# A recurrent attention and FFN kernel: keys first in the first stage, vector steps that lag, and the first three loop bodies in written-out orders

## The chip, the cores and the metric

The kernel runs on one core of a Trainium2 chip, in one launch. The metric is the device time of that launch in microseconds (us). A run is timed several times and its median is compared; one further execution is profiled, and the rows below are from that one.

## The reference

For 16 sequences of 256 tokens with 128 channels, the residual stream goes through a layer norm, a recurrent layer and a small FFN whose weights and activations are rounded to 4-bit blocks of 16. Cut to what matters:

```python
ctrl = xn @ W_ctrl + b_ctrl                 # update, angle, candidate, q, k, v, alpha, beta, gate
q, k, v = (silu(causal_conv4(t)) for t in (q_in, k_in, v_in)); q, k = unit_norm(q), unit_norm(k)   # per head of 8
def step(vec, St):                          # 256 of them, one after the other
    rot     = rotate(vec @ W_block, angle)  # pairs of channels
    vec_new = u * rot + (1 - u) * c         # the "vector" state, 128 a sequence
    delta   = v - St^T k                    # the "matrix" state: 16 heads of 8 x 8
    S_new   = alpha * St + beta * outer(k, delta)
    read    = S_new^T q
out = (concat(rmsnorm(read), rmsnorm(vec)) @ W_out + b_out) * sigmoid(gate)
# beside it: down(silu(gate(xq)) * up(xq)) on fp4-rounded operands; both meet the residual in the output
```

## The kernel before, in words

The 256 steps are cut into NC = 8 chunks of CT = 32 steps; a chunk is written `ch` and numbered c, its neighbours `prv`, `nxt`, `nxt2`, `nxt3`. Each engine has its own hand-written program: `before()` (the first stage, which sets up weights and the first chunk), `body(ch, c)` for each of the 8 chunks, and `after()`. The engines meet through counting semaphores, so every engine works strictly in the order in which its lines stand.

Six kinds of work belong to a chunk. **Projection**: PE transposes the normed tokens (`transpose_xn`), ACT copies them (`copy_xnt`, to XC and XNT), PE multiplies by four shifted tap weights each for q, k and v (`project` with tap columns, 8 instructions each) and by plain columns for angle, candidate, update gate and alpha/beta, two PSUM banks PJ in turn; ACT takes each bank out (`evac_qkv`, `evac_ang`, `evac_cand`, `evac_gates`). `angle_round`, `angle_rest` (Pool), `sine` (ACT) and `rotate` (PE) make the rotation terms. **Relayout**: the results lie with channels on partitions, and the recurrence wants (sequence, head) on partitions, so SP stores them to a scratch in HBM and loads them into LB (`store_qk`, `load_qk`, `store_v`, `load_v`, `store_rest`, `load_rest`). The first chunk's q and k (`relay_qk`) and its rotation terms (`relay_rest`) go straight from SBUF to SBUF, one DMA a sequence, split over the queues of SP and ACT. **Norms**: ACT squares q and k in LB (`squares`, to SQ), PE sums (`sumsq`, into GATE_B), ACT takes the root (`norms_sqrt`, to sr), DVE inverts (`inv_norms`). `prepb_norm` and `prepb_pair` (Pool; DVE for the first chunk), with `pair_dots` (DVE) between them, ready keys KK, queries Q and values for two steps at once.

**The recurrence** is DVE's: 16 `pair_step`s a chunk, each of two steps of the matrix state S. A pair runs MP (state times key), a reduce to D_B, DT (delta), `fill`, an outer product to D_B, two decays into S, an addition into S; each of these waits for the one before. Between them stand the four halves of two `vec_step`s (VP and its reduce), which carry the vector state. At the place of `fill` DVE does its other work, one piece at a pair: `first_fill` for chunk 0, `middle_fill`, `last_fill`. KB is the chunk's keys, copied into PSUM at pairs 0 and 8.

**Reads**: Pool multiplies all states of the chunk before with the queries (`reads_odd`, `reads_even`, tile PQ), DVE reduces (`reads_reduce`, tile R), then norm and output. **FFN**: rounding of the tokens (`x_scale` on DVE, `x_scaled` and `x_round` on Pool, `x_offset` on ACT), `transpose_xq`, four groups of `gate_up` (PE), `silu_gate` (ACT), `h_mul` (DVE), which free one another; then `h_scale` (DVE), `h_scaled` (Pool), `h_offset` (ACT), `h_round` (Pool) on a tile of 1408 columns, and `down` (PE), with `copy_ht` (ACT) between its four groups.

In a body DVE steps chunk c while the others do the projection of chunk c + 2, the FFN of c and c - 1, and the reads of c - 1. Body c of DVE starts with two waits:

```python
dve.wait_ge(*relaid(lb_in, c))               # rotation terms of this chunk in LB
dve.wait_ge(s["prepb"], PREP * c + PREP)     # keys, values and queries ready
load_keys(ch, 0)                             # the copy to K_B that marks a body's start in the trace
```

## Time and profile before

| | us |
|---|---|
| median of 3 runs | 518.08 (513.6 to 521.62) |
| profiled execution, its own time | 518.36 |
| its span in the trace | 516.6 |
| DVE busy in the span | 450.1 (87%) |
| PE, Pool, ACT busy | 378.2, 362.7, 248.1 |
| first stage, to the first K_B copy on DVE | 50.25 |
| bodies 0 and 1 | 67.2 and 61.3 |
| bodies 2 to 6 | 52.6 to 53.7 each |

The time lies 1.76 us above the span (518.36 less 516.6); what lies around the span is not in the trace. DVE carries the chain of steps, so its idle time is what to look for, and in which stretch it lies: before the first step, or in a body.

### The profile page before, as it was taken

Reading aid. Unit: us, or ns where it says so; the run is one execution under the profiler, and the core shown is the slowest. Engines: PE = TensorE matmul, PEld = TensorE weight load, DVE = VectorE, ACT = ScalarE, POOL = GpSimd, SP = SyncE. Lnnn points to the kernel's source line nnn. Section 1 sums busy time; section 2 is a strip of 40 time slices with the busy share of each in tenths; the row PEclk is TensorE's granted clock in tenths of the full one; section 3 lists DMA queues with packets and bytes.
Section 4 is the critical chain, followed back from the end, with each engine's and each line's share of the span. In section 5 each row is a group of like instructions: output and inputs, shape, how many; then the busy total and the mean of one; then the engine's idle time right before and its main releaser. Section 6 shows DMA issues by size and latency. Waiting matters only on the chain.

```text
span 516.6 us, 6055 instructions
## 1 busy us (share of the span) xinstructions
PE 378.2 (73%) x1313; PEld 227.8 (44%) x1313; DVE 450.1 (87%) x1720; ACT 248.1 (48%) x494; POOL 362.7 (70%) x290
## 2 busy tenths in 40 slices
PE   6978449745986799878987887789878385484635
PEld 2433226324634363736453634464546172253534
DVE  4834938956699999999999999999999999999984
ACT  2364463366249554765486548644564125143232
POOL 2360144828986996689869976998699759923961
PEclk9998868966888589668978898689878555585575
DMA  5165408400742193208440764075407410401233
GB/s 128 39 91 60 89 5 182 89 6 1 166 103 43 34 218 84 41 28 175 115 82 20 166 136 78 0 159 131 89 1 163 92 22 1 102 0 22 56 84 86
DMA packets 152171, 41.16 MB, mean 80 GB/s; under 512 B 135299, under 2 KB 150083, under 8 KB 152134
## 3 DMA queue, kind: packets, MB, share of 16 engines
q1 hardware_dynamic: 149358, 39.92, 37.2%
q10 hardware_dynamic: 2776, 0.85, 1.2%
q8 instruction: 11, 0.18, 0.2%
q14 instruction: 26, 0.21, 0.1%
HBM read 21.36 MB, written 18.09 MB: 76 GB/s over the span
## 4 chain that ended last, share of the span: by engine, by line
DVE 48%; PE 16%; POOL 15%; ACT 8%; issue 6%; DMA 3%; SPq 3%; POOLq 0%; DVEq 0%; ACTq 0%
DVE R L1250 7%; DVE MP L1370 6%; DVE S L1392 5%; DVE D_B L1375 5%; DVE D_B L1382 5%; POOL PQ L578 4%; DVE VP L1333 4%; PE PJ L1599 3%; DVE D_B L1340 3%; PE PJ L1611 3%; DVE S L1400 3%; PE GATE_B L1637 2%; DVE D_B L1183 2%; DMA LB<-ZR 2%; DVE HID L1210 2%
## 5 line engine op out<-in xcount | busy, mean ns | idle before, releaser
L1599 PE MATMUL PJ<-XC,w_tap 128*128 128x512 f32 x192 | 92.0, 625 | 4.2 <-ACT XC L845 3.9
L578 POOL TENSOR_TENSOR PQ<-S,Q 128x2048 f32<-128x2048 f32 (+4 forms) x25 | 73.8, 2975 | 3.5 <-DVE S L1400 3.4
L1599 PEld LDWEIGHTS PJ<-XC,w_tap 128*128 128x128 f32 x192 | 38.1, 201 | 49.4 <-issue 42.9
L1392 DVE SCALAR_TENSOR_TENSOR S<-S,GA,D_B 128x64 f32<-128x64 f32 x256 | 59.2, 272 | 0.0
L1333 DVE TENSOR_TENSOR VP<-LB,D_B 128x48 f32<-128x48 f32 x256 | 57.9, 226 | 0.0
L1370 DVE TENSOR_TENSOR MP<-S,K_B 128x256 f32<-128x256 f32 x128 | 53.6, 419 | 4.1
L1382 DVE TENSOR_TENSOR D_B<-K_B,DT 128x256 f32<-128x256 f32 x128 | 54.1, 423 | 1.4
L1375 DVE TENSOR_REDUCE D_B<-MP 128x32 f32<-128x256 f32 x128 | 53.4, 417 | 0.0
L1340 DVE TENSOR_REDUCE D_B<-VP 128x16 f32<-128x48 f32 x256 | 51.6, 202 | 0.0
L1611 PE MATMUL PJ<-YA,w_rot 128*128 128x512 f32 x32 | 26.1, 964 | 31.3 <-ACT RET L901 29.6
L1666 PE MATMUL UP_B<-w_gu,XQT 128*128 128x352 f32 x64 | 30.4, 560 | 25.0 <-DVE HID L1210 22.1
L532 POOL TENSOR_TENSOR HID<-HID,h_s 128x1408 f32<-128x1408 f32 x8 | 20.7, 2589 | 38.1 <-DVE h_s L1189 38.1
L1250 DVE TENSOR_REDUCE R<-PQ 128x256 f32<-128x2048 f32 (+5 forms) x18 | 38.8, 2154 | 6.8 <-POOL PQ L578 5.5
L1637 PE MATMUL GATE_B<-SQ,ident 128*128 128x128 f32 x128 | 28.3, 411 | 17.8 <-ACT SQ L919 17.8
L538 POOL TENSOR_TENSOR HID<-HM,HID 128x1408 f32<-128x1408 f32 x8 | 25.3, 3167 | 16.8 <-ACT HM L826 16.8
L1400 DVE TENSOR_TENSOR S<-S,D_B 128x128 f32<-128x128 f32 x128 | 36.6, 286 | 0.0
L1637 PEld LDWEIGHTS GATE_B<-SQ,ident 128*128 128x128 f32 x128 | 26.2, 312 | 20.2 <-ACT SQ L919 20.2
L1602 PE MATMUL PJ<-XC,w_all 128*128 128x512 f32 (+1 forms) x64 | 32.5, 604 | 0.6 <-ACT ZV L865 0.6
L1684 PE MATMUL T_B<-ident,HID 128*128 128x128 f32 (+1 forms) x96 | 21.5, 345 | 15.3 <-ACT HQT L957 9.8
L1661 PE MATMUL GATE_B<-w_gu,XQT 128*128 128x352 f32 x64 | 29.9, 554 | 3.7 <-ACT SG L949 3.2
L1696 PE MATMUL O_B<-w_dn,HQT 128*128 128x128 f32 (+1 forms) x192 | 32.4, 318 | 0.0
L949 ACT ACTIVATE SG<-GATE_B 128x352 f32<-128x352 f32 x32 | 14.7, 461 | 35.4 <-PE UP_B L1666 35.3
(234 smaller groups left out, 941.3 us busy)
## 6 DMA issues: line engine op xcount, KB each, us to landing
z_scratch<-ZR SPq DMA_DIRECT2D x7, 768.0 KB, 4.8
LB<-z_scratch SPq DMA_DIRECT2D x7, 768.0 KB, 6.6
OC<-reads_scratch SPq DMA_DIRECT2D x16, 256.0 KB, 3.3
qk_scratch<-ZQ SPq DMA_DIRECT2D x7, 512.0 KB, 3.8
LB<-qk_scratch SPq DMA_DIRECT2D x7, 512.0 KB, 4.5
v_scratch<-ZV SPq DMA_DIRECT2D x8, 256.0 KB, 3.4
LB<-v_scratch SPq DMA_DIRECT2D x8, 256.0 KB, 3.8
reads_scratch<-VH SPq DMA_DIRECT2D x8, 256.0 KB, 3.6
```

The lines of the kernel that those rows point to most:

```text
L578: g.tensor_tensor(PQ[x][:, m0:m1, :, 0:HD].rearrange("q m (h j) i -> q (m h) j i", j=HD), S[:, slot:slot + n].rearrange("q m h j i -> q (m ...
L1250: ins = v.tensor_reduce(R[:, x, m0:m1, :].rearrange("q m l -> q (m l)"), PQ[x][:, m0:m1, :, :].rearrange("q m l i -> q (m l) i"), AX.X, ADD)
L1333: v.tensor_tensor(VP[:, :, :].rearrange("q (g e) f -> q g e f", e=2), LB[p][:, :, 3:6, t].rearrange("q (g e) f -> q g e f", e=2), bcast(VR ...
L1340: v.tensor_reduce(VR[:, slot, :, 0:2], VP[:, :, :].rearrange("q (g e) f -> q g e f", e=2), AX.X, ADD)\
L1370: v.tensor_tensor(MP[:, :, :, :, :], bcast(S[:, slot], 1, 2), bcast(keys[:, 0:2, :].rearrange("q x (h i) -> q x h i", i=HD), 3, HD), MUL). ...
L1375: v.tensor_reduce(PD.rearrange("q l x -> q x l"), MP[:, :, :, :, :].rearrange("q x h j i -> q x (h j) i"), AX.X, ADD).then_inc(s["pred"], 1)
L1382: v.tensor_tensor(OP.rearrange("q x (h j i) -> q x h j i", j=HD, i=HD), bcast(keys[:, 2:4, :].rearrange("q x (h i) -> q x h i", i=HD), 3, HD),
L1392: ins = v.scalar_tensor_tensor(S[:, new, hl].rearrange("q j i -> q (j i)"), S[:, slot, hl].rearrange("q j i -> q (j i)"), GA[p][:, hl, m:m ...
L1400: v.tensor_tensor(S[:, new].rearrange("q h j i -> q (h j i)"), S[:, new].rearrange("q h j i -> q (h j i)"), OP[:, 1], ADD).then_inc(s["sta ...
L1599: ins = mm(o, w_tap[:, TAP_OF[u], j, :], XC[:, :, j:j + CT], start=(j == 0), stop=(j == TAPS - 1))
L1611: mm(PJ[f][:, :], w_rot[:, f].rearrange("q g e -> q (g e)"), YA[:, :], start=True, stop=True)\
L1637: ins = mm(SS.rearrange("q (h t) -> q h t", h=2), ident[:, :], SQ[:, :, :].rearrange("q (h i) t -> q h i t", i=HD)[:, :, i, :], start=(i = ...
```

## The change

The first chunk is taken in two parts. Its keys go first: PE projects k, alpha/beta, v, angle, update, candidate, and q last; `relay_keys` sends only k from SBUF to SBUF; `squares_keys`, `sumsq_half`, `norms_sqrt_half`, `inv_norms_half` and `prep_keys` ready the keys and values on DVE, and body 0 waits for these alone. q follows through HBM (`store_queries`, `load_queries`, then `squares_queries`, `prep_queries` on Pool and `query_dots` on DVE at pairs 9 and 10 of body 0), and so do the rotation terms (`store_rest`, `load_rest` in place of `relay_rest`). The vector steps of chunk 0 therefore lag by 6 pairs and those of chunk 1 by 3: `vec_places` gives none to the first pairs and six halves instead of four to the next ones. Body c > 0 waits for one count of prepb less (the query's scaling may still run), and for its rotation terms only where its first vector step stands.

Bodies 0, 1 and 2 are written out in orders of their own on all engines (`first_fill`, `second_fill`, `third_fill` on DVE). Layer norm moments of chunks 2 and 3 move from DVE (`ln_stats`, `ln_aggregate`) to ACT (`ln_moments`), whose root is now a separate item (`ln_root`); `angle_round` of chunks 1 and 2 and `ln_normal` of chunk 1 move to ACT; `rotations` of chunk 0 to Pool and ACT; the rounding of chunk 0's tokens moves from body 0 into the first stage. Bodies 3 to 7 and the end keep their order.

```diff
-LN_ACT, ANG_ACT = 4, 3
+LN_ACT, LN_POOL, ANG_ACT = 2, 4, 1
+LAGS = {0: 6, 1: 3}
+KEYS_SP = 12
...
+        def relay_keys(eng, b0, b1):
+            eng.wait_ge(s["pj_evac"], EVAC0["k"])
             for b in range(b0, b1):
+                eng.dma_start(LB[0][b * HH:(b + 1) * HH, :, 1, :], ZQ[:, b, 1, :]).then_inc(lb_qk[0], 16)
...
 # SP, first stage
-                relay_qk(sp, 0, 11)
+                relay_keys(sp, 0, KEYS_SP)
                 store_v((0, 0))
                 load_v((0, 0))
-                relay_rest(sp, 0, 10)
+                store_rest((0, 0))
+                store_queries()
+                load_x((1, 0))
+                load_rest((0, 0))
+                load_queries()
...
 # DVE
+            def vec_places(ch, m):
+                lag = LAGS.get(num(ch), 0)
+                if m < lag:
+                    return {}
+                if m >= 3 * lag:
+                    return {1: (2 * m, 0), 2: (2 * m, 1), 4: (2 * m + 1, 0), 5: (2 * m + 1, 1)}
+                first = 3 * (m - lag) + (min(m - lag, 2) if 3 * lag > NM else 0)
+                return {n: (first + (n - 1) // 2, (n - 1) % 2) for n in range(1, 7)}
...
+            def second_fill(ch, m):        # body 1
                 if m == 0:
+                    h_mul(prv, 3)
                 elif m == 1:
+                    h_scale(prv)
                 elif m == 2:
+                    ln_inverse(nxt2)
+                elif m == 3:
+                    x_scale(nxt)
...
+                elif m == 10:
+                    h_mul(ch, 2)
...
+                elif m == 14:
+                    ln_inverse(nxt3)
...
             def body(ch, c):
-                dve.wait_ge(*relaid(lb_in, c))
-                dve.wait_ge(s["prepb"], PREP * c + PREP)
+                if c == 0:
+                    dve.wait_ge(s["prep0"], 13)
+                else:
+                    dve.wait_ge(s["prepb"], PREP * c + PREP - 1)
...
 # Pool, body 2
+                elif c == 2:
+                    reads_odd(prv)
+                    reads_even(prv)
+                    h_round(prv)
+                    ret_cand(nxt)
+                    rotations(nxt)
+                    x_scaled(nxt)
+                    prepb_norm(nxt)
...
```

Three places show what stands in a row now. The first is ACT in the first stage, from its first evacuation (ZQ is q or k, ZV is v, AB alpha/beta, YA the angle, sr the root). Before:

```order
L864 ACTIVATE ZQ<-PJ,conv_bias 128x16 x3
L865 ACTIVATE ZQ<-PJ,conv_bias 128x16x29
L864 ACTIVATE ZQ<-PJ,conv_bias 128x16 x3
L865 ACTIVATE ZQ<-PJ,conv_bias 128x16x29
L881 ACTIVATE YA<-PJ,ang_bias 128x512
L252 DMA LB<-ZQ 8x16x64 x5
...
L905 ACTIVATE AB<-PJ,b_all 32x512
L774 DMA ab_scratch<-AB 32x16x32
L919 ACTIVATE SQ<-LB 128x1024
L927 ACT_TABLE_LOAD
L927 ACTIVATE sr<-GATE_B,eps 128x128
```

Now the same engine and place:

```order
L975 ACTIVATE ZQ<-PJ,conv_bias 128x16 x3
L976 ACTIVATE ZQ<-PJ,conv_bias 128x16x29
L1019 ACT_TABLE_LOAD
L1019 ACTIVATE AB<-PJ,b_all 32x512
L878 DMA ab_scratch<-AB 32x16x32
L256 DMA LB<-ZQ 8x16x32 x4
L975 ACT_TABLE_LOAD
...
L992 ACTIVATE YA<-PJ,ang_bias 128x512
L1152 ACT_TABLE_LOAD
L1152 ACTIVATE warm<-eps 128x1
L1038 ACTIVATE SQ<-LB 128x16x32
L1046 ACTIVATE sr<-GATE_B,eps 128x2x32
```

One evacuation of ZQ instead of two stands ahead of the relay and the squares, and candidate, sine and gates moved behind them; three table loads stand in between.

The second is DVE from the key copy of body 0 on, one pair. Before:

```order
L1355 COPY K_B<-KK 128x512
L1370 TENSOR_TENSOR MP<-S,K_B 128x256
L1333 TENSOR_TENSOR VP<-LB,D_B 128x48
L1375 TENSOR_REDUCE D_B<-MP 128x2x16
L1340 TENSOR_REDUCE D_B<-VP 128x8x2
L1379 TENSOR_TENSOR DT<-LB,D_B 128x32
L1183 TENSOR_REDUCE D_B<-XN 128x32
```

Now:

```order
L1531 COPY K_B<-KK 128x512
L1565 TENSOR_TENSOR MP<-S,K_B 128x256
L1572 TENSOR_REDUCE D_B<-MP 128x2x16
L1576 TENSOR_TENSOR DT<-LB,D_B 128x32
L1580 TENSOR_TENSOR D_B<-K_B,DT 128x256
L1590 SCALAR_TENSOR_TENSOR S<-S,GA,D_B 128x64 x2
L1601 TENSOR_TENSOR S<-S,D_B 128x128
```

The rows of the vector steps (VP) and the rounding of XN are gone from here; the vector rows return from the seventh pair on.

The third is Pool behind the reads (PQ) of a chunk, body 2. Before, x_scaled and prepb_norm of the next chunk follow at once:

```order
L578 TENSOR_TENSOR PQ<-S,Q 128x2048
L578 TENSOR_TENSOR PQ<-S,Q 128x16x8
L578 TENSOR_TENSOR PQ<-S,Q 128x240x8
L585 TENSOR_TENSOR PQ<-DT,BC 128x256
L532 TENSOR_TENSOR XH<-XN,xq_s 128x512
L296 TENSOR_TENSOR Q<-LB,sr 128x16x16x2
```

Now, in body 2:

```order
L656 TENSOR_TENSOR PQ<-DT,BC 128x256
L609 TENSOR_TENSOR HID<-HM,HID 128x1408
L611 TENSOR_TENSOR HID<-HM,HID 128x1408
L640 TENSOR_TENSOR HID<-HID,h_s 128x1408
L718 TENSOR_TENSOR ZR<-RET,CAND 128x16x32
L725 TENSOR_TENSOR ZR<-ZR,UPD 128x16x64
L603 TENSOR_TENSOR XH<-XN,xq_s 128x512
L297 TENSOR_TENSOR Q<-LB,sr 128x16x16x2
```

The three passes of `h_round` over the chunk before (HID) and the two ZR products moved from the end of body 1 to behind the reads of body 2.

## Rows read from the trace of the kernel before

**Rows 1.** Busy time by engine: first stage, bodies 0 to 2, between K_B copies

```profile
core 0: us, PE busy (x) PEld busy (x) DVE busy (x) ACT busy (x) POOL busy (x), PEclk, DMA share, GB/s
0.00:50.25 50.25, 39.77 (x95) 17.41 (x96) 25.82 (x75) 21.59 (x39) 15.58 (x26) 0.97 0.48 79
50.25:117.46 67.21, 42.02 (x117) 20.80 (x115) 50.90 (x223) 32.35 (x53) 28.08 (x28) 0.80 0.36 74
117.46:178.80 61.34, 46.17 (x153) 28.02 (x154) 51.56 (x201) 32.99 (x69) 54.10 (x39) 0.78 0.32 70
178.80:231.42 52.62, 44.60 (x158) 27.43 (x157) 51.80 (x203) 31.47 (x69) 42.29 (x34) 0.79 0.45 93
```

**Rows 2.** DVE's waits in the whole span: us in total, times, longest

```profile
DVE ln_sd L1172 <- ACT ln_sd L784: 11.8, 4, 5.6
DVE K_B L1355 <- DMA LB<-ZR: 7.0, 1, 7.0
DVE sr L1215 <- ACT sr L927: 6.1, 2, 4.4
DVE R L1250 <- POOL PQ L578: 5.5, 2, 4.5
```

**Rows 3.** DVE in order of time: end of the first stage, a plain pair

```profile
36.38 1.07 DVE L296 TENSOR_TENSOR Q<-LB,sr 128x512 f32<-128x512 f32 x1
...
50.25 0.69 DVE L1355 COPY K_B<-KK 128x512 f32<-128x512 f32 x1 [7.04 <-DMA LB<-ZR]
...
77.78 0.42 DVE L1370 TENSOR_TENSOR MP<-S,K_B 128x256 f32<-128x256 f32 x1
80.24 0.42 DVE L1370 TENSOR_TENSOR MP<-S,K_B 128x256 f32<-128x256 f32 x1
```

**Rows 4.** ACT in order of time, first stage

```profile
17.50 0.62 ACT L864 ACTIVATE ZQ<-PJ,conv_bias 128x16 f32<-128x16 f32 x3 [0.62 <-PE PJ L1599]
28.28 1.28 ACT L900 ACT_TABLE_LOAD   x1
29.57 0.69 ACT L900 ACTIVATE UPD<-PJ,b_all 128x512 f32<-128x512 f32 x1
31.80 1.06 ACT L919 ACTIVATE SQ<-LB 128x1024 f32<-128x1024 f32 x1 [0.40 <-DMA LB<-ZQ]
```

**Rows 5.** SP's queue in order of time: the relay of q and k

```profile
22.04 7.68 SPq L252 DMA_DIRECT2D LB<-ZQ  x11
```

**Rows 6.** PE in order of time: set-up product, taps of q and k, first of down

```profile
7.57 1.91 PE L1762 MATMUL T_B<-PQ,ones_row 1*128 1x512 f32 x2
...
11.31 9.51 PE L1599 MATMUL PJ<-XC,w_tap 128*128 128x512 f32 x16 [0.79 <-ACT XC L845]
...
127.73 0.55 PE L1684 MATMUL T_B<-ident,HID 128*128 128x128 f32 x3 [1.30 <-POOL HID L569]
```

**Rows 7.** Page, part 6: DMAs, KB each, us to landing

```profile
z_scratch<-ZR SPq DMA_DIRECT2D x7, 768.0 KB, 4.8
LB<-z_scratch SPq DMA_DIRECT2D x7, 768.0 KB, 6.6
```

**Rows 8.** Pool in order of time, body 0 and into body 1

```profile
96.31 0.32 POOL L317 TENSOR_TENSOR BC<-CQ,ABL 128x64 f32<-128x64 f32 x1
100.84 0.74 POOL L333 TENSOR_TENSOR LB<-LB,T 128x256 f32<-128x256 f32 x1
118.59 3.17 POOL L538 TENSOR_TENSOR HID<-HM,HID 128x1408 f32<-128x1408 f32 x1 [7.90 <-ACT HM L826]
127.63 1.27 POOL L647 TENSOR_TENSOR ZR<-RET,CAND 128x512 f32<-128x512 f32 x1
131.19 9.14 POOL L578 TENSOR_TENSOR PQ<-S,Q 128x2048 f32<-128x2048 f32 x3
```

**Rows 9.** ACT in order of time: end of down's first use

```profile
134.62 0.60 ACT L964 ACTIVATE GL<-O_B 128x512 f32<-128x512 f32 x1 [1.02 <-PE O_B L1696]
```

**Rows 10.** Groups of instructions, DVE, bodies 0 and 1 (busy us, mean ns)

```profile
L1162 DVE BATCH_NORM_STATS2 ln_st<-X 128x6 f32<-128x128 f32 x8 | 1.7, 278 | 0.0
```

**Rows 11.** The chain that ended last: a chunk's layer norm moments on ACT

```profile
316.93 1.18 ACT HM L795 x8
318.13 1.66 ACT HM L799 x8
```

More of the change, by code:

```diff
@@ L490, in body @@
                     load_rest(nxt)
-                if has(c, 3):
+                if c and has(c, 3):
                     load_x(nxt3)
@@ new lines, in body @@
+                    evac_qkv(nxt2, 2)
+                    ln_normal(nxt3)
+                    evac_cand(nxt2)
+                    sine(nxt2)
+                    squares(nxt2)
+                    out_gate(ch)
+                    evac_gates(nxt2)
+                    evac_ab(nxt2)
+                    h_offset(ch)
+                    out_gate(nxt)
+                    norms_sqrt(nxt2)
+                    evac_rotations(nxt2)
+                elif c == 1:
+                    silu_gate(ch, 1)
+                    copy_xnt(nxt2)
+                    evac_qkv(nxt2, 0)
+                    silu_gate(ch, 2)
+                    evac_qkv(nxt2, 1)
+                    silu_gate(ch, 3)
+                    evac_ang(nxt2)
+                    angle_round(nxt2)
+                    x_offset(nxt)
+                    for t in range(NG):
+                        copy_ht(prv, t)
+                    silu_down(prv)
+                    reads_square(prv)
+                    ln_moments(nxt3)
+                    ln_root(nxt3)
+                    reads_sqrt(prv)
@@ L1452, in before @@
                 v.tensor_scalar(wq_m, wq_m, 1.5, SPLIT, ALU.max, MUL).then_inc(cvd, 1)
[L1453 to L1461 removed]
+                taps(0, 3)
+                angle_round((0, 0))
+                inv_norms_half(1, s["k0_st"], s["k0_ri"])
@@ new lines, in third_fill @@
+            def third_fill(ch, m):
+                nxt, nxt3, prv, prv2 = move(ch, 1), move(ch, 3), move(ch, -1), move(ch, -2)
+                if m == 2:
+                    inv_norms(nxt)
+                    x_scale(nxt)
+                elif m == 3:
+                    h_mul(ch, 0)
+                elif m == 4:
+                    reads_reduce(prv, 1)
+                elif m == 5:
+                    h_mul(ch, 1)
+                elif m == 6:
+                    reads_reduce(prv, 0)
+                elif m == 7:
+                    h_mul(ch, 2)
+                elif m == 8:
+                    pair_dots(nxt)
+                elif m == 9:
+                    h_mul(ch, 3)
+                elif m == 10:
+                    h_scale(ch)
+                elif m == 12:
+                    vec_inv(prv2)
+                    ln_inverse(nxt3)
+                elif m == 14:
+                    reads_inv(prv)
@@ L1513, in middle_fill @@
                     reads_inv(prv)
-                elif m == 14 and has(c, -2):
+                elif m == 14:
                     final_sum(prv2)
@@ L1640, in sumsq, with sumsq_half @@
                 ins.then_inc(s["ss_ready"], 1)
+            def sumsq_half(n, ready, semaphore, gates=0):
+                pe.wait_ge(ready, 1)
+                if gates:
+                    pe.wait_ge(s["sg"], gates)
+                for i in range(HD):
+                    ins = mm(SS.rearrange("q (h t) -> q h t", h=2)[:, :, n * CT:(n + 1) * CT], ident[:, :],
+                             SQ[:, :, n * CT:(n + 1) * CT].rearrange("q (h i) t -> q h i t", i=HD)[:, :, i, :],
+                             start=(i == 0), stop=(i == HD - 1))
+                ins.then_inc(semaphore, 1)
             def reads_meansq(ch):
@@ L1809, in body @@
                     gate_up(ch, 3)
                     transpose_xq(nxt)
+                    project(nxt2, *TURNS[1])
+                    project(nxt2, *TURNS[2])
+                    gate_up(nxt, 0)
+                    for u, col in TURNS[3:5]:
+                        project(nxt2, u, col)
                     project(nxt2, *TURNS[5])
                     project(nxt2, *TURNS[6])
+                    sumsq(nxt2, NG + 1)
+                    out_gate(nxt)
+                    rotate(nxt2)
+                elif c == 1:
+                    gate_up(ch, 1, 3)
+                    transpose_xn(nxt2)
+                    project(nxt2, *TURNS[0])
+                    gate_up(ch, 2)
+                    project(nxt2, *TURNS[1])
+                    gate_up(ch, 3)
+                    project(nxt2, *TURNS[2])
+                    for t in range(NG + 1):
+                        down(prv, t)
+                    reads_meansq(prv)
+                    for n in range(3, 7):
+                        project(nxt2, *TURNS[n])
+                    sumsq(nxt2)
+                    transpose_xq(nxt)
```

526 lines of the change are left out of this document (351 added, 175 removed).

## The prediction

> **What bounds the kernel now.** I read the table of times first: DVE is busy for 87% of the span, so the kernel is DVE's chain of steps plus the time in which DVE has nothing to step. Second come the windows between key copies [rows 1]. What to see is where the idle time sits. Before the first key copy 50.25 us pass and DVE is busy for 25.82. Body 0 lasts 67.21 with 50.90 busy, body 1 61.34 with 51.56, body 2 52.62 with 51.80. The bodies from 2 on are full; the idle time beyond body 2's 0.8 is 15.5 in body 0 and 9.0 in body 1. Third, the waits by cause [rows 2]: 11.8 us on the layer norm root (ln_sd, two waits of up to 5.6 each in body 0), 6.1 on the norms' root (sr), 5.5 on the reads (R; 4.5 of it in body 1), and 7.0 once, at the first key copy. Last, DVE in order of time [rows 3]: that copy at 50.25 waited 7.04 for the relay of the rotation terms (LB<-ZR), so DVE was ready at 43.21. A plain pair takes 80.24 - 77.78 = 2.46 us, sixteen of them 39.4.
>
> So at most 13.4 (start) + 15.5 + 9.0 and about a microsecond in body 3 can be had, unless pieces of DVE's work vanish. All of the change lies in this stretch, up to 231.42 in the old trace, where body 3 starts.
>
> **The change part by part.**
>
> *Keys first.* The first evacuation of ZQ stood at 17.50 [rows 4], behind the first half of 16 taps that began at 11.31 and behind a set-up product of 1.9 us, which now comes later [rows 6]. I take 1.0 of those 1.9 as gained, so k leaves PSUM from 16.5 and is out at 17.65 (0.62 and some 0.5 for the rest of the bank). Before, both q and k had to be out and SP's eleven issues ran from 22.04 for 7.68, 0.70 each [rows 5]; their squares started at 31.80, 2.1 after the last issue. Now SP has twelve: 17.65 + 12 x 0.70 = 26.1, and 2.1 of landing makes 28.2. From the squares to DVE's first pass over them (36.38) 4.6 us passed for both halves; with half the columns in squares, sums and inverse I estimate 3.6, so 31.8. DVE's preparation took 36.38 to 43.21, 6.83; without the query's scaling (1.07) and its other passes I estimate 5.0. Body 0 can start at 36.8 + 0.1 = **36.9, 13.35 earlier** than before: 6.3 from the shorter way of the keys, and 7.04 because the rotation terms are waited for no longer. The bounds of this step are 34.9 (all 1.9 gained, and the sums half as long) and 40 (nothing gained on PE, and ACT's new order delaying the squares).
>
> What ACT does on that way is where rule and trace differ. Its order now has three table loads ahead of the root. The load at 28.28 took 1.28 and the next instruction began at 29.57 [rows 4], so a load costs 1.28 and nothing behind it, and the loads fit into the 10 us in which ACT waits for the relay. The Trainium skill, "ScalarE: Activation LUTs", section "What ACT_TABLE_LOAD costs", gives about 1283 ns for the load, which these rows confirm, and some 1380 ns of drain beside it, which they don't show; by the page, three loads would make 4.1 us more, and body 0 would start at 41 if all lay on the path.
>
> *The lag.* The first six pairs of body 0 carry no vector halves the next ten carry six instead of four, and two whole vector steps stand by themselves. A pair's matrix operations each wait for the one before, and vector halves sit in between, so I count nothing for leaving them out and 1.0 for the two whole steps (four halves of some 0.2 each, and their waits). The bounds are -2 and +3. The vector halves now need the rotation terms at pair 6, at 36.9 + 0.7 (key copy) + 6 x 2.46 + 1.35 (one rounding) = 53.7. These terms go through HBM: store 4.8, load 6.6 [rows 7]. Following candidate, sine, gates and rotation to the end of ACT's, PE's and Pool's new order, they lie ready in SBUF at about 44; with SP's issues between (the queries' store and a load of X are queued there) the load is issued at 49.7 and lands at 56.3. DVE **waits 2.3** at pair 6. It can be nothing, if the terms are ready at 41, and 7.0, what the relay cost [rows 2].
>
> *Bodies 0 and 1 without waits.* Their busy time is 50.90 + 51.56, and twice body 2's gaps of 0.8 make 104.1. Out go the moments of two chunks, 1.7 [rows 10] and their aggregates, some 0.8, the rounding of one chunk's tokens, 1.35, and two roundings of the angle, 0.9; in come the query's dots and inverse, 0.5, and the lag's 1.0. That is **100.9**; by the order of pieces 46.0 of it fall to body 0 (three gate products instead of four, no scale of the hidden tile) and 54.9 to body 1.
>
> *What body 1 waits for at its start.* `pair_dots` of chunk 1 now stands at the last pair of body 0. Behind it Pool's `prepb_pair` took from 96.31 (BC) to 101.58 (the values in LB), 5.3 [rows 8]. Some 1.8 us of the pair are left, so DVE **waits 3.5**: 36.9 + 46.0 + 2.3 + 3.5 = 88.7 for body 1 (before 117.46). This cover is gone because the piece was at pair 11 before.
>
> *The rooted chains in bodies 1 and 2.* With DVE earlier by 29 us, all that feeds its fills has to be earlier too. I followed one chain: the third gate product of chunk 1, at pair 10 of body 1, frees the gate banks; then come gate_up, the rounding of the angle (now ACT's), four groups of `down` with ACT's copies, which took from 127.73 [rows 6] to 134.62 [rows 9], 6.9, and behind them in ACT's queue the moments of chunk 4, 1.18 + 1.66 = 2.8 [rows 11], the root, and then the squares and norms, the token copies and the next gate. That makes about 37 us from that product to the first gate of chunk 2, and DVE comes to it after 29 us of work. So **8 us** of waiting, which I split: 3.3 at pair 14 of body 1 (`ln_inverse` behind ACT's root) and 4.7 at pairs 2 and 3 of body 2 (sr and SG). It can be none, if ACT and PE catch up, and it can be the whole of what these waits cost before, 11.8 + 6.1 of [rows 2]. Body 2 starts at 88.7 + 54.9 + 3.3 = 146.9.
>
> *Pool in body 2.* `h_round` took from 118.59 to 127.63, 9.0, and the reads 9.1 and 0.7 [rows 8]. They now follow one another in body 2, the reads first, and `down` of chunk 1 (6.9) stands behind both; its banks are needed for the second gate of chunk 2. I take **3.3** of waiting at pair 5. Pool then has 42.29 [rows 1], plus 9.0 of `h_round`, plus the two products of ZR and the rotation, about 59 in a body of 52.6, so the reads of chunk 2 come late in body 3: 3.7 of waiting where 1.0 was (the 5.5 of R less 4.5) [rows 2], **2.7** more. Bounds are 0 and 9 each. Body 3 starts at 146.9 + 52.6 + 4.7 + 3.3 = 207.5, 23.9 earlier than 231.42; from body 4 on 21.2 stay. After that the orders are as before, DVE is full, and nothing is given back.
>
> *The sum:* 516.6 - 21.2 = 495.4 of span, and 1.76 around it makes 497.2 against a profiled 518.36; the median of the runs, 518.08, lies 0.3 below that. I predict **497**.
>
> **The rivals.**
>
> *The new orders keep up.* All waits named after the start (2.3 + 3.5 + 8 + 3.3 + 2.7 = 19.8) vanish or shrink to a fifth. For it: PE and ACT were idle for 15 to 35 us in each of the two bodies [rows 1]. Against it: the chain of 37 us is made of waits for each other, not of busy time. Then 497.2 - 16 to 19.8 gives 477 to 481, and with half of the waits gone 487; the case reaches from 478 to 490.
>
> *More is given back.* In the bodies now 13 us shorter, PE's granted clock falls below the 0.80 and 0.78 of before [rows 1], or a wait that I split lies on two engines at once. Another 8 to 17 us of waiting gives 505 to 514, about 510.
>
> *The keys' way is no shorter.* Then the change doesn't do what it says: SP still issues about as many DMAs (12 against 11), 0.70 each, and if the first of them waits for ACT's alpha/beta and loads, the relay ends as before, at 31.8. Only the 7.04 is gained: 497.2 + 6.3 = 503.5, and with the later bodies pushed along by the same delays 505 to 512.
>
> *Table loads drain.* The loads on the keys' way would cost 3 x 1.38 = 4.1 more, and six on the chain through bodies 1 and 2 some 8: 497.2 + 4.1 + 8 = 509. The load rows in the trace, 1.28 with the next instruction right behind [rows 4], speak against it; the price is that of the page named above.
>
> *Slower: PE at its lower level.* PE was busy 42.02 + 46.17 = 88.2 us in bodies 0 and 1 at granted clocks of 0.80 and 0.78 [rows 1], a mix of 2.4 and 1.2 GHz. If all of this work ran at 1.2 GHz (0.50), it would take 88.2 x 0.79 / 0.50 = 139 us, and PE would be the bound in these bodies: 36.9 + 139 = 176 for body 2's start against 146.9, 29 later, so 526. It starts to bind once the mean clock is under 0.63 (88.2 x 0.79 / 110) and passes 518 at 0.53 (131 us). For it speaks that PE works in more and shorter pieces; against it, that the two bodies hold the same PE work in less time, with fewer idle stretches ahead of which it could fall.
>
> **How the numbers follow.** The forecast, 490 to 505, gets 0.50; the orders that keep up, 478 to 490, 0.19; more given back, 0.16; the keys' way no shorter, 0.05; table loads that drain, 0.04; slower, 0.06. The range is 480 to 511: it leaves out the slower case, the upper part of the second rival and a little below, under 2 in 10. A measurement of this kernel tells about 2% from no change, so the bounds are 507.7 and 528.4. Faster takes the forecast and the first rival whole, half of the three cases around 510 (0.12), 0.81, of which I leave 0.02 to others: 0.79. Within 2% are the rest of those, and the slower case up to 528, 0.17; slower by more, 0.04.
>
> **What would show it.** The key copies on DVE should stand near 36.9, 88.7, 147 and 207.5. Body 0's wait at pair 6 should be on LB<-z_scratch; body 1's first wait on Pool; then ln_sd at pair 14 of body 1, sr and SG early in body 2, R in body 3. The first step is wrong if the first copy stands after 40, the lag if plain pairs with six halves take over 2.6, the chain if DVE's idle time in bodies 1 and 2 is under 4 or over 20. A granted clock of PE below 0.65 there would point to the slower case, ACT rows that start more than 1.4 after a table load to the draining one. What I have argued least is how the four orders meet: 20 us of waits worked out by following one chain.

## The result, and the profile after

The median of twelve runs of the changed kernel is 511.94 us (510.32 to 513.76), against 518.08 (513.6 to 521.62, twelve runs) before: a ratio of 0.9895, 95% interval 0.9869 to 0.9921, so 1% faster. The forecast was 497, with a range from 480 to 511; the time lies just above the range, and the gain is 6 us where 21 were forecast. The profiled execution has a span of 509.8 and a time of 511.66.

The busy time by engine comes first, between the key copies of DVE that begin a body, for the first stage and bodies 0 to 3. It answers to [rows 1].

```profile
core 0: us, PE busy (x) PEld busy (x) DVE busy (x) ACT busy (x) POOL busy (x), PEclk, DMA share, GB/s
0.00:36.17 36.17, 23.23 (x50) 10.26 (x50) 25.04 (x70) 19.31 (x31) 18.45 (x29) 0.86 0.35 72
36.17:92.88 56.71, 48.79 (x145) 24.94 (x146) 46.67 (x196) 37.49 (x86) 25.46 (x28) 0.85 0.50 105
92.88:153.44 60.56, 42.94 (x153) 22.89 (x151) 55.60 (x208) 41.39 (x84) 47.55 (x38) 0.97 0.39 84
153.44:218.24 64.80, 48.73 (x185) 33.20 (x184) 52.05 (x203) 39.78 (x81) 48.88 (x36) 0.79 0.40 81
218.24:277.47 59.23, 48.56 (x179) 29.38 (x180) 52.01 (x203) 35.03 (x75) 51.41 (x41) 0.84 0.43 92
```

The bodies' starts tell where the gain is made and where it goes. Body 0 starts at 36.17 instead of 50.25, 14.1 earlier; body 1 is 24.6 earlier (92.88 against 117.46) and body 2 still 25.4 (153.44 against 178.80). Then body 2 takes 64.80 where it took 52.62 and body 3 takes 59.23 where it took 53.72: body 3 starts 13.2 earlier, body 4 only 7.7. By the end 6.8 are left. DVE's waits from the end of the first stage to body 4 (total, times, longest) answer to [rows 2]:

```profile
DVE HID L1385 <- ACT SG L1077: 14.4, 3, 7.1
DVE VP L1509 <- DMA LB<-z_scratch: 4.7, 1, 4.7
DVE ln_sd L1344 <- ACT ln_sd L911: 3.9, 1, 3.9
DVE K_B L1531 <- POOL LB L334: 3.7, 1, 3.7
DVE SM L1477 <- PE UP_B L2029: 2.0, 1, 2.0
DVE R L1426 <- POOL PQ L649: 1.2, 1, 1.2
DVE sr L1390 <- ACT sr L1054: 0.8, 1, 0.8
```

The two waits of up to 5.6 on the layer norm root in body 0 and the relay's 7.0 ahead of it have gone; one of 3.9 on the root stands in body 1. What stands out now is a name that hardly mattered before: HID from SG, the gate product of the FFN, 14.4 us in three waits, one of 2.1 and one of 7.1 in body 2 and one of 5.2 in body 3. The longest is followed back in three engines' rows in order of time, first Pool in body 2 (L649 and L656 are the reads of chunk 1, the three HID rows are `h_round` of chunk 1), then PE, then DVE, with ACT's row that makes the input of `h_round` ahead of them; they answer to [rows 8] and [rows 6]:

```profile
153.25 1.47 ACT L935 ACTIVATE HM<-HM,eps 128x1408 f32<-128x1408 f32 x1
...
153.42 9.16 POOL L649 TENSOR_TENSOR PQ<-S,Q 128x2048 f32<-128x2048 f32 x3
162.54 0.68 POOL L656 TENSOR_TENSOR PQ<-DT,BC 128x256 f32<-128x256 f32 x1
163.17 3.16 POOL L609 TENSOR_TENSOR HID<-HM,HID 128x1408 f32<-128x1408 f32 x1
...
169.66 2.58 POOL L640 TENSOR_TENSOR HID<-HID,h_s 128x1408 f32<-128x1408 f32 x1
...
172.30 0.90 PE L1977 MATMUL T_B<-ident,HID 128*128 128x128 f32 x3 [6.66 <-POOL HID L640]
...
182.25 0.52 DVE L1385 TENSOR_TENSOR HID<-SG,UP_B 128x352 f32<-128x352 f32 x1 [7.11 <-ACT SG L1077]
```

ACT had the offset of chunk 1's hidden tile (HM) ready at 154.7 (153.25 + 1.47). Pool had begun the reads 1.3 us before, and its `h_round` starts at 163.17 without a wait: Pool is the cause. PE stood 6.66 us for HID, did `down` from 172.30 on, and only behind it the next gate_up, whose gate reached DVE at 182.25, 7.11 late.

### The profile page after: what moved, and what is told of

Read it like the earlier page. It is cut to its first block, busy times and chain, and to the rows that moved or that the text cites. A ratio compares the mean times of both kernels' runs of the same rounds, so it can differ in the third digit from the quotient of the medians.

```text
span 509.8 us, 6116 instructions
## 1 busy us (share of the span) xinstructions
PE 376.8 (74%) x1329; PEld 229.7 (45%) x1329; DVE 449.5 (88%) x1695; ACT 270.9 (53%) x549; POOL 367.2 (72%) x295
## 4 chain that ended last, share of the span: by engine, by line
DVE 51%; POOL 18%; PE 16%; ACT 7%; issue 6%; DMA 2%; SPq 1%; ACTq 1%; POOLq 0%; DVEq 0%
DVE R L1426 6%; DVE S L1590 6%; DVE MP L1565 6%; DVE D_B L1572 5%; POOL PQ L649 5%; DVE D_B L1580 5%; DVE VP L1509 4%; DVE D_B L1516 4%; DVE S L1601 3%; PE PJ L1893 2%; DVE D_B L1358 2%; DVE HID L1385 2%; PE PJ L1881 2%; PE GATE_B L1917 1%; PE T_B L1941 1%
## 5 line engine op out<-in xcount | busy, mean ns | idle before, releaser
L649 POOL TENSOR_TENSOR PQ<-S,Q 128x2048 f32<-128x2048 f32 (+4 forms) x25 | 73.8, 2979 | 3.6 <-DVE S L1601 3.6
L1959 PE MATMUL UP_B<-w_gu,XQT 128*128 128x352 f32 x64 | 29.3, 543 | 22.9 <-DVE HID L1385 20.0
L1977 PE MATMUL T_B<-ident,HID 128*128 128x128 f32 (+1 forms) x96 | 22.9, 363 | 22.8 <-ACT HQT L1085 11.9
L1884 PE MATMUL PJ<-XC,w_all 128*128 128x512 f32 (+1 forms) x64 | 34.4, 637 | 4.8 <-ACT ZV L976 2.6
L1893 PE MATMUL PJ<-YA,w_rot 128*128 128x512 f32 x32 | 22.1, 827 | 20.8 <-ACT RET L1012 20.8
L1989 PE MATMUL O_B<-w_dn,HQT 128*128 128x128 f32 (+1 forms) x192 | 34.6, 335 | 0.0
L1989 PEld LDWEIGHTS O_B<-w_dn,HQT 128*128 128x128 f32 (+1 forms) x192 | 32.3, 250 | 0.7 <-ACT HQT L1085 0.5
L1941 PE MATMUL T_B<-RS,ident 128*128 128x64 f32 x112 | 21.7, 369 | 14.1 <-ACT v_s L1124 7.2
```

Of the source, the lines that this page charges most:

```text
L649: g.tensor_tensor(PQ[x][:, m0:m1, :, 0:HD].rearrange("q m (h j) i -> q (m h) j i", j=HD), S[:, slot:slot + n].rearrange("q m h j i -> q (m ...
L1884: ins = mm(PJ[u % 2][0:w, :].rearrange("q (b t) -> q b t", t=CT), w_all[:, col:col + w], XC[:, :, BACK:], start=True, stop=True)
L1989: ins = mm(O_B[:, u * 128:(u + 1) * 128], HQT[u % 2][0:w, n, :], w_dn[0:w, n, :], start=(n == 0), stop=(n == 2))
```

## The experiments

Theory A was formed from these rows: no engine is full in bodies 0 to 3, the waits are made by the order in which Pool, SP and ACT take their pieces, above all in body 2. Theory B held against it that PE, busy for all of 180 to 200, had become the bound, and theory C that ACT's added moments and table loads had. Each run was timed beside the kernel before, whose median lay between 517.31 and 519.10 in these series; ratios are to it. Kernels of different series are therefore compared by ratio, a hundredth being 5.2 us. All edits are to the changed kernel (0.9895).

**1. Rounding ahead of the reads** (Pool, body 2).

```diff
                 elif c == 2:
+                    h_round(prv)
                     reads_odd(prv)
                     reads_even(prv)
-                    h_round(prv)
```

> Edit: on Pool, body 2, the three passes of h_round over chunk 1's hidden tile stand ahead of the reads of chunk 1, not behind them. Theory A (Pool's order gives the gain back): in the changed kernel HM was ready at 154.7, h_round ran only from 163.2 to 172.3, down from 172.3 to 180.4, and DVE's second gate product of body 2 waited 7.1 us for it. With h_round from about 154.7 that wait falls under 1, the reads end about 9 later, at 172, for which their reduction waits 1 to 4, the wait on SG in body 3 (5.2) shrinks; body 3 starts at 212 to 214 (218.24) and the median is 502 to 507 (511.94). Theory B (PE has no room in bodies 1 to 3, it is busy for all of 180 to 200): the second gate product still waits over 4 and the median stays within 510 to 513. Theory C (ACT's moments and table loads are the cause): as B, with ACT busy ahead of the gate.

Measured: 506.32 (504.48 to 509.11), ratio 0.9803 (0.9726 to 0.9879). Pool's rows of that kernel:

```profile
155.89 3.18 POOL L609 TENSOR_TENSOR HID<-HM,HID 128x1408 f32<-128x1408 f32 x1 [1.32 <-ACT HM L935]
...
164.93 9.15 POOL L649 TENSOR_TENSOR PQ<-S,Q 128x2048 f32<-128x2048 f32 x3
...
195.24 1.27 POOL L711 TENSOR_TENSOR YA<-YA,YN 128x512 f32<-128x512 f32 x1
...
196.54 0.63 ACT L1000 ACTIVATE YA<-YA 128x512 f32<-128x512 f32 x1 [3.28 <-POOL YA L711]
```

The second gate product waits 1.4 instead of 7.1, body 2 lasts 57.26 instead of 64.80, and the kernel is 4.8 us faster by the ratios (5.6 by the medians) for one line in another place. The two intervals just touch, but none of its four times reaches the lowest of the changed kernel's twelve, 510.32. B and C, which left 510 to 513, fall for this wait. What A had wrong is that body 3 would gain as well: SG still waits 5.0 there.

**2. The angle ahead of the keys** (with 1). The last row above leads to it: Pool took up YA at 195.24, behind `prepb_pair`, and ACT's sine stood 3.28 for it at 196.54.

```diff
                     gates(prv)
+                    angle_rest(nxt2)
                     prepb_pair(pool, g.tensor_tensor, nxt)
-                    angle_rest(nxt2)
```

> Edit: the hidden tile's rounding ahead of the reads as before, and in body 2 Pool's angle_rest of chunk 4 ahead of prepb_pair of chunk 3. With the first edit alone body 3 still waited 5.0 us on SG and 1.5 on the reads: ACT stood 3.3 us at 196.5 for the angle, which Pool took up at 195.3 behind prepb_pair, and sine, root, h_offset, norms, gates and rotation came behind that. Theory A (order on Pool): sine starts some 6 earlier, ACT's h_offset and all behind it 3 to 5, the waits of body 3 fall under 2 together, and the median is 2 to 5 below that of the first edit alone (506.3): 501.5 to 504.5. Rival (the chain is bound elsewhere, by the hidden tile's scale on DVE at pair 10 or by the projection's banks): SG of body 3 waits over 4 still, median 505.5 to 507.

Measured: 501.65 (501.10 to 505.07), ratio 0.9674 (0.9622 to 0.9727), another 6.7 us by the ratios, 4.7 by the medians. Pool's angle and ACT's sine in this kernel:

```profile
187.17 1.28 POOL L711 TENSOR_TENSOR YA<-YA,YN 128x512 f32<-128x512 f32 x1 [3.08 <-ACT YN L918]
...
192.00 0.62 ACT L1000 ACTIVATE YA<-YA 128x512 f32<-128x512 f32 x1
```

The sine now runs at 192.00 with no wait of its own. Body 2 lasts 56.21 instead of 57.26 and body 3 58.13 instead of 59.34; the two profiled executions lie 2.6 apart in span (502.7 and 500.1), so the trace accounts for less than the medians show. The wait on SG in body 3 falls from 5.0 to 3.9, and with the reads' 1.5 beside it not under 2, so A had the median right and these waits too small.

**3. The rotation terms' load on SP**, tried in two ways. In the changed kernel SP's queue reads as follows in the first stage, in order of time; four loads of X stand between the terms' store and their load:

```profile
44.62 0.39 SPq L457 DMA_DIRECT2D z_scratch<-ZR  x1
47.02 0.36 SPq L422 DMA_DIRECT2D qk_scratch<-ZQ  x1
47.43 4.22 SPq L410 DMA_DIRECT2D X<-hidden_in  x4
51.69 0.56 SPq L465 DMA_DIRECT2D LB<-z_scratch  x1
```

The first way takes the load ahead of the queries' store and of X:

```diff
                 store_rest((0, 0))
+                load_rest((0, 0))
                 store_queries()
                 load_x((1, 0))
-                load_rest((0, 0))
```

> Edit: in SP's first stage the load of chunk 0's rotation terms stands right behind their store, ahead of the queries' store and of the four loads of X. It was issued at 51.69, though the store (issued 44.62, 4.6 to landing) was done near 49.3. Theory A: the wait at pair 6 of body 0 falls from 4.7 to about 2.3, body 1 starts at 90.5 and all later bodies, whose chains start from DVE's steps, come 2.4 earlier: median about 509.5. Rival: the 2.4 are given back at the start of body 1 (Pool's keys, a wait of 3.7 now) or at pair 14 of body 1 (root), since those chains do not start from DVE: body 2 still starts at 153 to 154, median 511 to 513.

Measured: 515.15 (512.06 to 515.84), ratio 0.9938 (0.9904 to 0.9971) and no faster than the changed kernel: 2 us slower by the ratios, with a span of 513.2 against 509.8. The wait at pair 6 does fall to 2.3, as expected, and body 0 still takes 60.45 instead of 56.71: waits of 2.0 (SG), 2.4 (sr) and 1.1 (CQ) come up in it. The rows of SP and ACT say why:

```profile
50.11 1.96 SPq L422 DMA_DIRECT2D qk_scratch<-ZQ  x1
...
57.02 0.69 ACT L976 ACTIVATE ZQ<-PJ,conv_bias 128x512 f32<-128x512 f32 x1 [7.67 <-issue]
```

The queries' store is issued at 50.11 instead of 47.02 and lands 6.8 later, at 56.9; it reads the buffer ZQ that ACT's next evacuation (chunk 1) writes and waits for in the code, and that evacuation stands at 57.02 after 7.67 of idle time, 52.40 in the changed kernel. The price lies with the queries' store, which A's reading and its rival had both left out; the second way, which leaves that store in its place, bears this out.

The second way leaves that store where it is and takes X away from the front of the load:

```diff
                 load_v((0, 0))
+                load_x((1, 0))
                 store_rest((0, 0))
                 store_queries()
-                load_x((1, 0))
                 load_rest((0, 0))
```

> Edit, on the changed kernel: on SP, first stage, the four loads of X stand ahead of the rotation terms' store instead of between the queries' store and the rotation terms' load; so the terms come earlier without X coming later. Theory A: the wait at pair 6 falls from 4.7 to 2.3, no new wait in body 0, body 1 starts 2 to 2.4 earlier than 92.88; of this half or more is lost at the root in body 1 as with the dots (3.9 grows to 5), and the median is 510 to 511.5 (511.94). Rival (X's transfer was not what made body 0 longer when the terms were taken first): waits on SG and sr of body 0 come up again and the median is 513 to 515.

Measured: 508.65 (506.91 to 511.85), ratio 0.9802 (0.9744 to 0.9861), 3 to 5 us below the changed kernel. SP's rows:

```profile
39.49 1.77 SPq L410 DMA_DIRECT2D X<-hidden_in  x4
45.03 0.39 SPq L457 DMA_DIRECT2D z_scratch<-ZR  x1
47.38 0.38 SPq L422 DMA_DIRECT2D qk_scratch<-ZQ  x1
49.81 0.56 SPq L465 DMA_DIRECT2D LB<-z_scratch  x1
```

The load is issued at 49.81 and pair 6 waits 2.6. Nothing is lost at the root in body 1 (3.93 against 3.86), so this part of A was too cautious; body 2 starts 1.7 earlier.

**4. Keys of chunk 1 a pair earlier** (DVE, body 0): inverse at pair 12 instead of 13, third gate product at 13, dots at 14 instead of 15.

```diff
-                elif m == 13:
+                elif m == 12:
                     inv_norms(nxt)
-                elif m == 14:
+                elif m == 13:
                     h_mul(ch, 2)
-                elif m == 15:
+                elif m == 14:
                     pair_dots(nxt)
```

> Edit: in body 0 DVE's inverse of chunk 1's norms stands at pair 12 instead of 13, the third gate product at 13, the pair dots at 14 instead of 15. Theory A: the wait of 3.7 at body 1's start falls to 0.5 to 1.5, body 1 starts at 90 to 90.7 (92.88), body 2 at 151, median 509 to 510. Rival: the chain that ends with ACT's root at pair 14 of body 1 does not start from DVE, so that wait grows from 3.9 to over 6, body 2 starts at 153 to 154 and the median is 511 to 513.

Measured: 510.86 (506.50 to 511.60), ratio 0.9855 (0.9782 to 0.9927); 0.9895 lies inside the interval, so the median alone shows nothing. The trace does: the wait at body 1's start is 1.26 instead of 3.74 and body 1 starts at 90.73 instead of 92.88, but the root at pair 14 then waits 5.05 instead of 3.86 and body 2 starts at 152.44, 1.0 earlier. Half is given back at the root, between A and its rival.

**5. ACT's moments earlier in body 1**, first with edit 1:

```diff
                     silu_gate(ch, 2)
+                    ln_moments(nxt3)
                     evac_qkv(nxt2, 1)
 ...
                     reads_square(prv)
-                    ln_moments(nxt3)
                     ln_root(nxt3)
```

> Edit: the hidden tile's rounding ahead of the reads as before, and in body 1 ACT takes the moments of chunk 4 behind its third gate of chunk 1, where it was idle for 3 us at 127.6, instead of behind the copies of down; the root stays. Theory A (the wait of 4 at pair 14 of body 1 is ACT's 2.8 of moments on the way to the root): it falls to about 1, body 2 starts 2.5 to 3 earlier, and the median is 503 to 505 (506.3). Rival: the early moments delay the projection's banks on ACT and PE, and the time is made up later: waits on SG in bodies 2 and 3 grow by as much, median 506 to 508.

Measured: 514.13 (511.61 to 517.28), ratio 0.9929 (0.9885 to 0.9973), 6.5 slower than edit 1 alone by the ratios. ACT's row at the new place, and SP's rows ahead of it:

```profile
137.74 0.31 ACT L900 ACTIVATE HM<-X 128x128 f32<-128x128 f32 x1 [10.11 <-DMA X<-hidden_in]
...
124.95 0.36 SPq L457 DMA_DIRECT2D z_scratch<-ZR  x1
...
130.52 3.64 SPq L410 DMA_DIRECT2D X<-hidden_in  x4
```

ACT stood 10.11 us for X of chunk 4, whose load SP issues at 130.52, behind the store of chunk 2's rotation terms, which it issues only at 124.95. Neither theory had looked at where X comes from. All five edits together:

> All five edits together: rounding ahead of the reads and the angle ahead of prepb_pair on Pool in body 2, moments of chunk 4 earlier on ACT in body 1, inverse and dots of chunk 1 one pair earlier on DVE in body 0, the loads of X ahead of the rotation terms on SP. Theory A (each of the waits is a matter of the order, and no engine is full): body 1 starts at 88.5, body 2 at 147 to 149, body 3 at 203 to 206, median 494 to 500. Rival (PE, busy for four fifths of bodies 0 to 3, has become the bound, and the waits only change their names): body 3 starts at 209 or later and the median is 502 to 507.

Measured: 507.70 (505.03 to 510.05), ratio 0.9792 (0.9736 to 0.9848): A's figures are missed by far (body 3 starts at 215.35), and the time lies just above the rival's range. But the failed edit costs about as much here, body 1 lasts 65.02, and the run doesn't tell A from its rival. So it was run without that edit:

> Four of the five edits, without the early moments, which alone made body 1 5.4 us longer because ACT stood 10.1 us for X of chunk 4: rounding ahead of the reads and angle ahead of prepb_pair on Pool (body 2), inverse and dots of chunk 1 a pair earlier on DVE (body 0), the loads of X ahead of the rotation terms on SP. Theory A (waits are a matter of order): body 1 starts at 89, body 2 at 150 to 151, body 3 at 205.5 to 207.5, median 496.5 to 500. Rival (with DVE 4 earlier the same chains on PE and ACT are only waited for longer): body 2 starts at 152 or later, body 3 at 209 or later, median 501 to 503.

Measured: 500.82 (499.25 to 503.54), ratio **0.9636** (0.9591 to 0.9682), span 497.5. Bodies start at 36.0, 89.2, 149.7 and 207.0, within A's figures or just ahead of them; the median is 0.8 above its range and just short of the rival's, whose starts, 152 and 209 or later, did not come. Then X of chunk 4 was loaded earlier too, so that the early moments could be judged:

```diff
                     store_ab(nxt2)
+                    if c == 0:
+                        load_x(move(ch, 4))
                     store_rest(nxt2)
 ...
-                if c and has(c, 3):
+                if c > 1 and has(c, 3):
                     load_x(nxt3)
```

> As the four edits, and X of chunk 4 is loaded by SP ahead of the store of chunk 2's rotation terms (which waits to about 125, SP being free from 111), so that ACT's early moments of chunk 4 find it. Theory A: the early moments failed because of X alone; now ACT does not wait for X, the root's wait at pair 14 of body 1 falls from 4 to 5 to 1 to 2, body 2 starts 2.5 to 3.5 earlier than with the four edits, and the median is 1.5 to 3.5 lower. Rival (ACT has no free 2.9 us there: its bank copies come later and PE with them): SG in body 1 waits again, and the median is that of the four edits or higher.

Measured: 501.88 (499.34 to 503.67), ratio 0.9647 (0.9597 to 0.9698): the same as the four edits. DVE's waits for the layer norm root of chunk 4 (ln_sd, pair 14 of body 1) and the norms' root of chunk 3 (sr, pair 2 of body 2), first with four edits, then with the early moments:

```profile
DVE ln_sd L1344 <- ACT ln_sd L911: 3.8, 1, 3.8
DVE sr L1390 <- ACT sr L1054: 0.8, 1, 0.8
```

```profile
DVE ln_sd L1346 <- ACT ln_sd L913: 1.2, 1, 1.2
DVE sr L1392 <- ACT sr L1056: 3.6, 1, 3.6
```

Body 1 becomes 2.7 shorter (57.85 against 60.52) as the root's wait falls from 3.8 to 1.2, and 2.8 of it come back at sr in body 2. ACT's evacuation of v, its next work behind the two roots, tells why; first with four edits, then with the early moments:

```profile
146.97 0.69 ACT L976 ACTIVATE ZV<-PJ,conv_bias 128x512 f32<-128x512 f32 x1
```

```profile
148.56 0.69 ACT L978 ACTIVATE ZV<-PJ,conv_bias 128x512 f32<-128x512 f32 x1 [1.82 <-PE PJ L1883]
```

Counted from each execution's own body 0 (36.02 and 37.66), ACT's root comes 2.6 earlier, but this row stands at 110.9 in both, since ACT now waits 1.82 for PE's bank, and sr follows at 120.9 and 121.1. A second chain, over PE (`down` and the taps of v behind it), was as long as ACT's moments and had been hidden by them; to shorten one of the two is worth nothing by itself.

**6. No lag.** `LAGS = {0: 0, 1: 0}`, once on the changed kernel and once with the four edits.

> Edit: no lag of the vector steps in chunks 0 and 1 (0 instead of 6 and 3 pairs), so that body 0 must wait for the rotation terms at its first pair; all else as in the changed kernel. Body 0's first vector half then starts at about 57.8 where its key copy stood at 36.17. Theory A (all later chains start from DVE's steps): body 1 starts at 107 to 109 instead of 92.88 and nothing of these 15 is made good: median 524 to 528. Rival (the chains of PE, ACT and Pool in bodies 1 to 3 do not hang on DVE, and a later DVE only waits less): body 3 starts at under 224 and the median is 512 to 518, so that the lag and the early start are worth under 6.

Measured: 521.65 (518.95 to 525.34), ratio 1.0097 (1.0059 to 1.0135). DVE's key copies that begin bodies 0, 1 and 2, and its waits of over 0.3 between them:

```profile
35.98 0.69 DVE L1531 COPY K_B<-KK 128x512 f32<-128x512 f32 x1
...
57.89 0.23 DVE L1509 TENSOR_TENSOR VP<-LB,D_B 128x48 f32<-128x48 f32 x1 [20.76 <-DMA LB<-z_scratch]
...
105.86 0.69 DVE L1531 COPY K_B<-KK 128x512 f32<-128x512 f32 x1 [3.99 <-POOL LB L334]
...
160.91 0.18 DVE L1344 RECIPROCAL ln_sd<-ln_sd 128x4 f32<-128x4 f32 x1 [3.98 <-ACT ln_sd L911]
...
165.14 0.68 DVE L1531 COPY K_B<-KK 128x512 f32<-128x512 f32 x1
```

Body 0 stands 20.8 for the rotation terms; body 1 starts 13.0 later than with the lag (105.86), body 3 8.8 later (227.04), and the end is 10.5 later by the ratios, 9.7 by the medians. Of the 13.0, some 4 are made good: 2.9 in body 2, whose waits shrink (4.4 instead of 7.1 at pair 5), and 1.3 in body 1, whose work is shorter without the lag. The rival has part of the mechanism, and the number lies between the two. The rows also give the price of the lag itself: less these waits bodies 0 and 1 take 45.1 and 55.3, together 100.4, where the changed kernel takes 48.3 and 56.7, 105.0.

> As the four edits, but no lag of the vector steps (0 instead of 6 and 3 pairs), so that body 0 stands still for the rotation terms at its first pair. With the changed kernel's own orders the lag was worth 9.7 us of the 21 by which it lets the steps begin earlier. Theory A (the early start was lost to Pool's order in body 2): with the orders mended the lag is worth more, 13 to 18, and this run's median is 511 to 516. Rival (it is lost to chains in bodies 0 and 1 that do not start from DVE's steps): the lag is still worth 8 to 11 and the median is 505 to 510.

Measured: 513.34 (511.56 to 515.22), ratio 0.986 (0.9813 to 0.9907), above the four edits of the same series by 12.5 in the medians and 11.6 by the ratios, just short of A's 13 to 18 and above the rival's 8 to 11; the median itself lies within A's range. In the traces body 1 starts 13.2 later than with the lag (102.38 against 89.21), body 3 16.1 later (223.01 against 206.95), where the pair without the four edits came down to 8.8. So with the orders mended little or nothing of the early start is given back between these bodies, as A has it. How much more the lag is worth then is not shown: the trace without the lag is of the slowest of its four times and the other of the fastest, and the medians would not tell 12.5 from 9.7. The lag's own price is there again: less their waits bodies 0 and 1 take 100.6 without it and 105.3 with it.

## Why the prediction was wrong

By its own steps, with the measured number behind each:

- *Keys first*: right in kind, and in the time partly by luck. Body 0 was to start at 36.9 and starts at 36.17. The relay, the squares of the keys and DVE's first pass over the keys, in order of time:

```profile
15.80 8.19 SPq L256 DMA_DIRECT2D LB<-ZQ  x12
...
26.04 0.61 ACT L1038 ACTIVATE SQ<-LB 128x512 f32<-128x512 f32 x1
...
31.57 1.01 DVE L345 TENSOR_TENSOR KK<-LB,sr 128x512 f32<-128x512 f32 x1
```

  The relay that took 7.68 for eleven issues [rows 5] takes 8.19 for twelve. It begins 1.9 and the squares 2.2 earlier than forecast (17.65 and 28.2), but from the squares to DVE's pass 5.5 go by where 3.6 were estimated: the two misses nearly cancel.
- *Table loads*: right, on the keys' way they cost their own time alone. The load ahead of alpha/beta on the keys' way and what follows it, in ACT's order of time:

```profile
15.79 1.28 ACT L1019 ACT_TABLE_LOAD   x1
17.09 0.68 ACT L1019 ACTIVATE AB<-PJ,b_all 32x512 f32<-32x512 f32 x1
```

  1.28 us, and the next instruction 0.02 later. The trace shows nothing of the drain that the Trainium skill ("ScalarE: Activation LUTs", section "What ACT_TABLE_LOAD costs") gives beside it. Elsewhere their own time may count: six loads, 7.7 us, stand in ACT's unbroken row of work from 143.60 to the gate at 167.19, for which DVE waits 2.1 in body 2. No run takes them out.
- *The wait at pair 6*: right in kind, sized 2.3 (its own terms, 49.7 + 6.6 less 53.7, make 2.6) and measured 4.67. I had the load issued at 49.7; it was issued at 51.69, because the four loads of X ahead of it held SP for 4.22. With X out of its way it was issued at 49.81, and the wait was 2.6.
- ***The lag and the work of bodies 0 and 1***: 100.9 forecast without waits, 1.0 of it for the lag. Less their waits they measure 56.71 - 4.67 = 52.0, with 3.74 at its end, so 48.3, and 60.56 - 3.86 = 56.7; together 105.0, no less than before (104.3 by the same reckoning: 67.21 and 61.34 less 15.4 and 8.9 of waits over 0.3 us). The run without the lag tells the two parts from each other: there they measure 100.4, so the pieces taken from DVE freed what was forecast to within 0.5, and the lag costs 4.6 instead of 1.0, above its bound of 3. Not the missing halves are dear or cheap (a pair lasts 2.43 without them and 2.46 with four) but the added ones. The two pairs with eight halves (from 52.68 and 60.45) take 0.64 and 0.93 more than the same pairs without the lag, waits left out. A pair with six takes 0.05 more where it holds nothing else, and 0.1 to 0.5 more where it holds other pieces. The sign that was named, plain pairs with six halves over 2.6, could not show it: three of the fourteen such pairs are plain, and they last 2.50.
- *Body 1's start*: 3.5 forecast, 3.74 measured; the early dots show it to be Pool's keys. *Pair 14 of body 1*: 3.3 forecast, 3.86 measured. Both right.
- ***Pool in body 2***: this is the term that failed most, just ahead of the lag. The order was seen and the mechanism named, but the wait at pair 5 was put at 3.3 and measured 7.11. Pool's reads begin when the last state of body 1 is there (153.42, the body's start 153.44) and `h_round`, `down` and the gate follow in a row, so whatever DVE saves between the body's start and pair 5 is lost in the wait: the waits at pairs 2 and 3 came out at 2.9 instead of 4.7, and 1.8 went into this one; `down` took 8.1 (172.30 to 180.37) where I had 6.9. A wait of 2.0 for PE's sum at the body's end (SM) was not in the forecast at all. In all body 2 waited 12.0 instead of 8.0. Edits 1 and 2 together, the second of which also shortens body 3, took 10 us off the kernel by the medians and 11 by the ratios, most of what was missing.
- *Body 3*: 2.7 more than before was forecast, from late reads. It is 5.5 longer than before (59.23 against 53.72), and the reads are the smaller part (1.22): SG waits 5.17. Edit 2 takes 1.1 of it beyond edit 1; 3.1 to 3.9 stay in every kernel with both edits and the lag. The trace narrows this down. From PE's sums of the norms to the `gate_up` that SG waits for, 17.5 us pass (208.37 to 225.89), as before the change (215.72 to 233.28), with PE's granted clock at 0.50, the lower level, in the first 7 to 8 us of both. So neither that stretch nor the clock in it has changed; it begins 9.9 ahead of the body's start where it began 15.7 ahead. Why it begins no earlier is left open.

So the misses add up: 2.4 at pair 6, 3.6 at the lag's own work, 0.5 at the other work of bodies 0 and 1, 0.6 and 0.2 at the root and at body 1's start, 4.0 in body 2, 2.8 in body 3, 1.0 in small things after it, less 0.7 at the start, make 14.4, and 21.2 - 14.4 is the 6.8 by which the span fell. What came is the second rival, "more is given back" (505 to 514), by the half of it that speaks of waits, with the lag's work, which no rival had, beside them: the forecast's mechanisms with four sizes too small (the wait at pair 6, the lag, Pool in body 2, the gate in body 3). Its other half, a lower clock of PE, did not come: the granted clock is 0.85 and 0.97 in bodies 0 and 1, above the 0.80 and 0.78 of before, and 0.79 in body 2 as before, so the slower case had nothing in its favour either. The range ended inside that rival, and the case got too small a chance: each wait was taken as a term of its own, though a wait that ends at another engine's time swallows what is saved before it in the same body.

## What to carry to other kernels

An early start is worth what the slowest queue behind it lets through, less what the early start itself costs: when steps come 25 us earlier, look on each other engine for the long piece without a deadline (here reads of 9.8 us) that stands ahead of a short chain with one, and compare when that chain's input is ready with when its engine takes it up. A DMA issue that is moved drags every buffer with it: before passing a store, ask who waits to write what it reads. When work is pushed together, price it in the places that already hold other work: a run that takes out only the pushing gave that price (4.6 us where 1.0 was counted), and plain places did not. Where the removal of one wait brings another of the same size, look for a second chain that was hidden behind the first; the number to ask for is the start of the next body and not the wait.

## What the runs showed that was not expected

Four loads of X held SP for 4.22 us, from 47.43 to 51.69, where the same four took 1.77 at 39.49, and the queries' store took 1.96 to issue at 50.11 in the first of SP's edits against 0.36 at 47.02: the runs show the difference, 1.6 and 2.45 us for the same issues at another time, and not its cause. And in a pair that holds no other piece, what lies between the matrix operations costs almost nothing. The first operation of a pair on DVE, in order of time, at two pairs of body 0 without vector halves and two with six of them, to be laid beside [rows 3]:

```profile
42.95 0.42 DVE L1565 TENSOR_TENSOR MP<-S,K_B 128x256 f32<-128x256 f32 x1
...
45.38 0.42 DVE L1565 TENSOR_TENSOR MP<-S,K_B 128x256 f32<-128x256 f32 x1
...
76.56 0.42 DVE L1565 TENSOR_TENSOR MP<-S,K_B 128x256 f32<-128x256 f32 x1
...
79.06 0.42 DVE L1565 TENSOR_TENSOR MP<-S,K_B 128x256 f32<-128x256 f32 x1
```

Such a pair takes 2.43 us without its four vector instructions, 2.46 with them [rows 3] and 2.50 with six: the matrix operations, each waiting for the one before, are the pair. Where a pair with six or eight holds other pieces too, this is no longer so, as the price of the lag shows.
